# Attention probabilities turned on VectorE and through DRAM, and attended two steps later

## The edit

For steps 11 to 27 TensorE no longer turns the probabilities. VectorE turns their 32 x 32 blocks, the blocks go to DRAM and come back in place, and the pair is attended in step `g+2` instead of `g+1` (pair 27 at the end of step 28). From batch 3 on, y's product stands in step `c = 1` and W_o's in `c = 2`. In the steps `short(g)` (13, 17, 21, 25) the order of products, drains and splits is another. One of the two low parts of a turned pair, and one of the two of the turned tokens in the short steps, is made by GpSimd; two additions of GpSimd move to other steps.

```diff
+        if i >= 3:
+            return [("v", i, ALL_K), ("y", i - 2, range(NT)), ("wo", i - 1, ALL_K), ("w1", i - 2, ALL_K)][c]
...
+        FIRST_BY_DMA, LAST_BY_DMA = 11, LAST - 4
+        def by_dma(g):
+            return FIRST_BY_DMA <= g <= LAST_BY_DMA
+        def attended_late(g):
+            return g == LAST_BY_DMA
+        def attended_in(g):
+            return [k for k in (g - 2, g - 1) if k >= 0 and (k == g - 2) == by_dma(k) and not attended_late(k)]
+        def short(g):
+            return g % PAIRS == 1 and by_dma(g) and by_dma(g - 2)
...
+            def turn_probabilities(g):                       # SyncE
+                k = dma_index(g)
+                aside = prob_aside[k % 2]
...
+                sp.wait_ge(prob_blocks_ready, (k + 1) * 2)
+                for a in range(QUADS):
+                    sp.dma_start(aside[:, :, a, :].rearrange("q r x -> r q x"),
+                                 prob_blocks[a * QUAD:(a + 1) * QUAD, :, :, :, :].rearrange("p q e c j -> p q (e c j)")).then_inc(prob_aside_ready, 16)
+                sp.wait_ge(prob_aside_ready, (k + 1) * QUADS * 16)
+                if 1 <= k and g < LAST_BY_DMA:
+                    sp.wait_ge(pT_hi_done, g * 2)
+                    sp.wait_ge(pT_ready, g * 2)
+                sp.dma_start(turned_home(g).rearrange("p a e c j -> p (a e c j)"), aside.rearrange("q r a x -> (q r) (a x)")).then_inc(prob_turned_ready, 16)
...
+            def pT_lo_of_turned(g, e):                       # GpSimd for e = 1, VectorE for e = 0
+            def hT_lo(n, part):                              # GpSimd, short steps, part 1
+            def pT_hi_of_turned(g, e):                       # ScalarE
...
+            def blocks_of(g, e):                             # VectorE
...
+                dve.wait_ge(prob_ready, g * 2 + e + 1)
+                dve.transpose(prob_blocks[:, :, e, :, :].rearrange("p q c j -> p c q j"),
+                              prob[:, e, :, :, :].rearrange("p m t (q r) -> p (m t) q r", q=QUADS)).then_inc(prob_blocks_ready, 1)
...
+                if by_dma(g):                                # VectorE, ahead of omain and of q's and k's drains
+                    blocks_of(g, 0)
+                    if short(g):
+                        drain("ht", i + 1, 0)
+                    blocks_of(g, 1)
...
             for g in range(1, LAST - 1):                     # TensorE
                 i, c = divmod(g, PAIRS)
-                turn(g - 1)
+                if not by_dma(g - 1):
+                    turn(g - 1)
                 scores(g)
                 qk_phase(g + 2, 0, ALL_K)
+                if c == 2 and short(g - 1):
+                    rows_phase("wo", i - 1, 0, ALL_K[:3])
+                    qk_phase(g + 2, 1, ALL_K[:2])
+                    rows_phase("wo", i - 1, 0, ALL_K[3:])
+                    attend_phase(g - 2, 0)
+                    qk_phase(g + 2, 1, ALL_K[2:3])
+                    attend_phase(g - 2, 1)
+                    qk_phase(g + 2, 1, ALL_K[3:])
+                    product_phase(g, 1)
+                    continue
                 product_phase(g, 0)
-                attend_phase(g - 1, 0)
+                if short(g):
+                    qk_phase(g + 2, 1, ALL_K)
+                    attend_phase(g - 2, 0)
+                    rows_phase("y", i - 2, 1, range(0, 1))
+                    attend_phase(g - 2, 1)
+                    rows_phase("y", i - 2, 1, range(1, NT), swapped=False)
+                    continue
+                for k in attended_in(g):
+                    attend_phase(k, 0)
```

More of the change, by code:

```diff
@@ L68, in finished_in @@
         return (kind, n) if chunks[-1] == (NT if kind == "y" else DC) - 1 else None
-    HALVES_OF_FRONTS = 2 * (sum(3 if n in (0, 1) else 1 for n in range(NB - 2)) + 2)
+    HALVES_OF_FRONTS = 2 * (sum(3 if n in (0, 1) else 2 for n in range(NB - 2)) + 2)
     BEFORE = {}
@@ L121, in adjacency_layers @@
         low = sb("low", [P, 2 * NT])
-        prob = sb("prob", [P, 2, NT, N])
+        prob = sb("prob", [P, 2, NT, NT, P])
         total = sb("total", [P, 2 * NT])
@@ L128, in adjacency_layers, with in_blocks @@
         z = stage[:, 0, 0:NT, :]
+        def in_blocks(tile):
+            return tile.rearrange("p k (s e c j) -> p (k s) e c j", s=2, e=2, j=QUAD)
+        prob_blocks, prob_turned = in_blocks(stage[:, 0, 2:4, :]), in_blocks(stage[:, 1, 2:4, :])
+        prob_aside = nc.dram_tensor("prob_aside", (2, QUADS, QUAD, QUADS, QUADS * QUADS * QUAD // 2), F32).ap()
         h2 = split_pair("h2", [P, NT, D])
@@ L206, in adjacency_layers @@
         h_blocks_ready, h_aside_ready, h_turned_ready = (sem(n) for n in ("h_blocks_ready", "h_aside_ready", "h_turned_ready"))
+        prob_blocks_ready = sem("prob_blocks_ready")
+        prob_turned_ready, prob_aside_ready = sem("prob_turned_ready"), sem("prob_aside_ready")
+        FIRST_BY_DMA, LAST_BY_DMA = 11, LAST - 4
         FIRST_BY_BLOCKS = 4
@@ L216, in half_of, with output_split_in, turned_home, dma_index @@
             return slice(e * HD, (e + 1) * HD)
+        def by_dma(g):
[4 more added lines that the diff above has]
+            return [k for k in (g - 2, g - 1) if k >= 0 and (k == g - 2) == by_dma(k) and not attended_late(k)]
+        def output_split_in(g):
+            return [k for k in (g - 3, g - 2) if k >= 0 and (k == g - 3) == (by_dma(k) and not attended_late(k)) and k != LAST_BY_DMA - 1]
+        def short(g):
+            return g % PAIRS == 1 and by_dma(g) and by_dma(g - 2)
+        def turned_home(g):
+            return prob_blocks if g == LAST_BY_DMA else prob_turned
+        def dma_index(g):
+            return g - FIRST_BY_DMA
+        def turned_by_pe(g):
+            return sum(1 for k in range(g + 1) if not by_dma(k))
         def in_quarters(tile):
@@ L308, in turn_blocks @@
                 sp.dma_start(h_turned.rearrange("p a k t j -> p (a k t j)"), h_aside.rearrange("q r a x -> (q r) (a x)")).then_inc(h_turned_ready, 16)
+            def turn_probabilities(g):
+                k = dma_index(g)
+                aside = prob_aside[k % 2]
+                if k == 0:
+                    for piece in (2, 3):
+                        sp.wait_ge(w_lo["w1"][piece], 1)
+                if k >= 2:
+                    sp.wait_ge(prob_turned_ready, (k - 1) * 16)
+                sp.wait_ge(prob_blocks_ready, (k + 1) * 2)
[7 more added lines that the diff above has]
+                sp.dma_start(turned_home(g).rearrange("p a e c j -> p (a e c j)"), aside.rearrange("q r a x -> (q r) (a x)")).then_inc(prob_turned_ready, 16)
             load_w_after("wo", "wq")
@@ L319, in _ @@
                     load_x(RING - 1)
+                if c == 0 and i >= 3:
+                    store_out(i - 3)
+                if by_dma(g):
+                    turn_probabilities(g)
                 if c == 3 and FIRST_BY_BLOCKS <= i + 2 < NB:
                     turn_blocks(i + 2)
-                if c == 0 and i >= 3:
-                    store_out(i - 3)
                 if c == 0 and i >= 3 and i - 3 + RING < NB:
@@ L365, in weight_lo @@
                                    ALU.subtract).then_inc(w_lo[name][k], 1)
+            def pT_lo_of_turned(g, e):
+                pool.wait_ge(pT_hi_done, g * 2 + e + 1)
+                pool.tensor_tensor(in_quarters(pT[1][:, e, :, :]), turned_home(g)[:, :, e, :, :].rearrange("p a c j -> p c a j"),
+                                   in_quarters(f32(pT[0][:, e, :, :])), ALU.subtract).then_inc(pT_ready, 1)
+            def hT_lo(n, part):
+                pool.wait_ge(hi_done["ht"], count_of(n, part))
+                pool.tensor_tensor(in_quarters(hT[1][:, chunks_of(part), :]), h_chunks(part),
+                                   in_quarters(f32(hT[0][:, chunks_of(part), :])), ALU.subtract).then_inc(drained["ht"], 1)
             def oT_lo(g):
@@ L395, in _ @@
                 i, c = divmod(g, PAIRS)
-                if g >= 2:
-                    oT_lo(g - 2)
+                for k in output_split_in(g):
+                    oT_lo(k)
                 if 2 <= g < 2 + DC:
@@ L406, in _ @@
                     pool.dma_start(b1bias, b1.partition_broadcast(P)).then_inc(b1_loaded, 16)
-                if c == 1 and i >= 3:
-                    h2_lo(i - 2)
+                if by_dma(g - 2) and g - 2 in attended_in(g):
+                    pT_lo_of_turned(g - 2, 1)
                 for e in range(2):
                     pool.wait_ge(rtotal_ready, g * 2 + e + 1)
-                    pool.tensor_tensor(prob[:, e, :, :], prob[:, e, :, :],
-                                       rtotal[:, e * NT:(e + 1) * NT].unsqueeze(2).to_broadcast((P, NT, N)),
+                    pool.tensor_tensor(prob[:, e, :, :, :], prob[:, e, :, :, :],
+                                       rtotal[:, e * NT:(e + 1) * NT].unsqueeze(1).unsqueeze(3).to_broadcast((P, NT, NT, P)),
                                        ALU.mult).then_inc(prob_ready, 1)
+                if c == 0 and i >= 3:
+                    h2_lo(i - 2)
```

(116 more changed lines are left out.)

## What the kernel has to compute

```python
def layer0(x, adj, Wq, bq, Wk, bk, Wv, bv, Wo, bo):       # H = 8 heads of HD = 64
    b, n, d = x.shape
    q = (x @ Wq + bq).reshape(b, n, H, HD)
    k = (x @ Wk + bk).reshape(b, n, H, HD)
    v = (x @ Wv + bv).reshape(b, n, H, HD)
    scores = jnp.einsum('bqhd,bkhd->bhqk', q, k) / jnp.sqrt(jnp.float32(HD))
    scores = scores + (1.0 - adj)[None, None, :, :] * -1000000000.0
    attn = jax.nn.softmax(scores, axis=-1)
    out = jnp.einsum('bhqk,bkhd->bqhd', attn, v).reshape(b, n, d)
    return out @ Wo + bo

def layer1(x, adj, weight, bias):
    y = jnp.einsum('nm,bmd->bnd', adj, x)
    return jnp.einsum('bnd,do->bno', y, weight) + bias

h = jnp.maximum(_layernorm(x), 0.0)
x = x + layer0(h, adj, ...)
h = jnp.maximum(_layernorm(x), 0.0)
x = x + layer1(h, adj, ...)
```

## The kernel as it stood

| | before |
|---|---|
| median of 3 runs | 339.72 us |
| profiled execution, its own time | 339.79 us |
| its span (core 4, the slowest; cores 336.8 to 338.0) | 338.0 us |
| TensorE busy (matmul / weight load) | 332.0 / 313.9 us (98% / 93%) |
| VectorE, ScalarE, GpSimd busy | 242.1, 227.5, 182.5 us |
| granted TensorE clock | 0.999 on core 4, 1.0 on the others |
| chain of waits: TensorE, VectorE, ScalarE, DMA | 89%, 5%, 2%, 2% |
| DMA moved | 19.32 MB, mean 57 GB/s |

### Its profile

One profiled execution on the slowest core, in us unless ns is written; L12 is line 12 of the kernel. 1 busy time (PEld: TensorE's weight loads), 2 busy tenths in 40 slices (PEclk: granted clock), 3 DMA queues, 4 the chain that ended last, 5 costly groups with the idle time before them and its releaser, 6 DMA issues.

```text
span 338.0 us, 10948 instructions; the slowest of 8 cores (336.8 to 338.0 us)
## 1 busy us (share of the span) xinstructions
PE 332.0 (98%) x4511; PEld 313.9 (93%) x4511; DVE 242.1 (72%) x692; ACT 227.5 (67%) x591; POOL 182.5 (54%) x221
## 2 busy tenths in 40 slices
PE   8999999999999999999999999999999999999996
PEld 8899998899899999999999999999999999999885
DVE  3797778688779855988369766698658763668663
ACT  2869777677877676666766677676767756775340
POOL 2364856766398527383284833666263642974340
PEclk9999999999999999999999999999999999999999
DMA  6969400000001062002500034000500000000103
GB/s 174 284 196 198 151 2 2 2 3 4 2 2 33 13 178 64 3 2 64 151 37 3 2 89 164 2 3 2 166 25 2 3 32 33 3 0 2 64 0 126
DMA packets 13833, 19.32 MB, mean 57 GB/s; under 512 B 972, under 2 KB 7640, under 8 KB 13784
## 3 DMA queue, kind: packets, MB, share of 16 engines
q1 hardware_dynamic: 13624, 18.10, 18.3%
q0 software_dynamic: 160, 0.52, 1.1%
HBM read 12.33 MB, written 6.29 MB: 55 GB/s over the span
## 4 chain that ended last, share of the span: by engine, by line
PE 89%; DVE 5%; ACT 2%; DMA 2%; issue 1%; POOL 1%; SPq 0%; POOLq 0%; ACTq 0%; DVEq 0%
PE dense L931 37%; PE dense L875 25%; PE probT L1036 9%; PE score L1017 7%; PE probT L999 4%; DMA stage<-L_gnn_Wq 2%; PE dense L1155 2%; PE score L1155 1%; PE dense L1172 1%; PE probT L854 1%; DVE hT_lo L617 1%; PE dense L1055 1%; DVE pT_lo L617 1%; ACT prob L564 1%; PE score L854 0%
## 5 line engine op out<-in xcount | busy, mean ns | idle before, releaser
L411 POOL TENSOR_TENSOR prob<-prob,rtotal 128x512 f32<-128x512 f32 x64 | 65.8, 1041 | 60.7 <-DVE rtotal L691 60.7
L564 ACT ACTIVATE prob<-logit,low 128x256 f32<-128x256 f32 x128 | 64.3, 505 | 27.4 <-DVE low L744 26.6
L875 PE MATMUL dense<-hT_hi,wq_hi 64*128 64x256 f32 x208 | 58.2, 280 | 0.1
L875 PE MATMUL dense<-hT_hi,wk_hi 64*128 64x256 f32 x208 | 58.2, 280 | 0.0
L875 PE MATMUL dense<-hT_hi,wk_lo 64*128 64x256 f32 x208 | 57.8, 278 | 0.0
L875 PE MATMUL dense<-hT_hi,wq_lo 64*128 64x256 f32 x208 | 57.7, 278 | 0.0
L875 PE MATMUL dense<-hT_lo,wq_hi 64*128 64x256 f32 x208 | 57.6, 277 | 0.0
L875 PE MATMUL dense<-hT_lo,wk_hi 64*128 64x256 f32 x208 | 57.6, 277 | 0.0
L370 POOL TENSOR_TENSOR oT_lo<-omain,oT_hi 128x256 fp32r<-128x256 f32 x32 | 23.7, 740 | 60.0 <-ACT oT_hi L510 60.0
L709 DVE SCALAR_TENSOR_TENSOR omain<-probT,bias_cols,orest 64x256 f32<-64x256 f32 x64 | 30.6, 478 | 34.2 <-ACT orest L506 33.0
L744 DVE CUSTOM_DVE_ANT_0 logit<-score,mask 128x256 f32<-128x256 f32 x128 | 48.5, 416 | 7.0 <-PE score L1017 7.0
(11 more groups left out here) (200 smaller groups left out, 1114.2 us busy)
## 6 DMA issues: line engine op xcount, KB each, us to landing
xr<-x SPq DMA_DIRECT2D x7, 512.0 KB, 3.7
out<-xr SPq DMA_DIRECT2D x7, 512.0 KB, 5.0
h_aside<-h_blocks SPq DMA_DIRECT2D x16, 128.0 KB, 2.7
h<-h_aside SPq DMA_DIRECT2D x4, 512.0 KB, 4.4
stage<-L_gnn_Wq SPq DMA_DIRECT2D x4, 256.0 KB, 6.4
stage<-L_gnn_Wk SPq DMA_DIRECT2D x4, 256.0 KB, 6.5
xr<-L_gnn_Wv SPq DMA_DIRECT2D x2, 512.0 KB, 6.8
stage<-L_gnn_Wo SPq DMA_DIRECT2D x4, 256.0 KB, 4.8
```

The costliest lines, as they stand in the source:

```text
L411: pool.tensor_tensor(prob[:, e, :, :], prob[:, e, :, :], rtotal[:, e * NT:(e + 1) * NT].unsqueeze(2).to_broadcast((P, NT, N)), ALU.mult).t ...
L564: act.activation(prob[:, e, t, :], logit[:, e, t, :], ACT.Exp, bias=low[:, k:k + 1], scale=-1.0, accum_out=total[:, k:k + 1]).then_inc(exp ...
L875: mm = pe.matmul(accs[part][:, 0:N], (wq, wk)[part][s][own, k, cols(c)], hT_of(n // PAIRS)[m][own, k, :], start=(phase == 0 and k == 0 and ...
```

## Expected

The prediction took TensorE to bound the kernel where the change acts: 339.7 - 8.3 saved + 1.7 lost in short steps and at steps 28 and 29 = 333.1 us. It put the likeliest at 332.8 us, range 330.8 to 337.0.

## Measured

Run time went up by 3.8%.

The changed kernel takes 352.69 us (median of four runs, 351.35 to 353.85) against 339.83 us for the kernel before (four runs too): the ratio is 1.0376, 95% interval [1.0338, 1.0414]. It is slower by 12.9 us, where 332.8 us was forecast. The profiled execution took 352.63 us with a span of 350.5 us on core 0 (cores 344.7 to 350.5).

The account below looks back on a forecast made before the run.

Parts of the forecast that it names:

- The saving: On TensorE in steps 11 to 27: dropping the probabilities' turn takes off 17 x 0.49 = 8.3 us.
- No stall from latency: The way through DRAM, some 17 us, lands before the attending two steps on, at 22 to 25 us; no stall.
- The short steps: Four steps of about 7.35 us, where VectorE waits for GpSimd before turning blocks and draining q and k: 0.3 us each.
- The named mechanism: In the short steps VectorE waits for GpSimd's scaling before the block turns, delaying q's and k's drains: 0.3 us each.
- The return to one step: At steps 28 and 29, where the pipeline's delay returns to one step: about 0.5 us lost.
- The named way to a slower kernel: VectorE's wait for GpSimd's scaling holds TensorE 0.8 us in each of 17 steps: 345.0 us; chance of slower 0.08.

## Looking back

### Why the prediction was wrong

**The main cause.** The change is slower by 12.9 us because the new way through DRAM made TensorE wait in two places, and these waits, with what followed them, cost 19.5 us as a mean over the cores, more than the 9.2 us that it saved. First, SyncE issues in program order. At the turn from one batch's four steps to the next it waited for the tokens' blocks to land in DRAM while the probabilities' blocks stood ready; those went out 3.4 us late. VectorE, with one tile for blocks, waited up to 2.2 us for them in the short step that follows (steps 13, 17, 21 and 25), and TensorE waited up to 1.8 us for q and k behind it, 6.9 us over four steps. With only SyncE's order changed, at the same bytes, the kernel took 347.5 instead of 352.7 us. Second, step 28, which returns from two steps' delay to one, took 18.5 us where 11.6 us of work is in it; with only the order of its parts changed it took 14.0 us and the kernel 348.7 us. With both the kernel took 341.0 us, ratio 1.0007 [0.9995, 1.0019]: what was left of the losses (5.7 us behind the short steps, 0.8 us in them, 2.4 us in step 28) is as much as the saving.

**The saving was right.** The forecast took 17 x 0.49 = 8.3 us from TensorE. Undisturbed steps went from 10.65 to 10.11 us, 0.54 each and 9.2 us in all.

**"No stall from latency" failed.** This step compared the length of the way, some 17 us, with the time of the attending that needs it, 22 to 25 us. That comparison was sound: behind the short steps TensorE waited up to 1.8 us for q and k and at most 0.4 us for turned probabilities. (One figure in it was low: issuing the four writes, taken at 1.5 us, took 1.75 us.) But the way has other users. Its block tile is wanted again one step later, and its queue also carries the tokens' blocks, results and inputs, with a wait for each landing. The page before showed these transfers on the same queue, and the diff put them behind each other.

**The short steps were mis-sized.** The forecast gave 0.3 us for each of the four, from VectorE waiting for GpSimd's scaling ahead of the drains. Measured were 2.65 us in the interval behind each, 10.6 us over four. SyncE's order explains about half: with it mended the interval was 11.5 instead of 12.8 us, against 10.1 us of TensorE's work. The named mechanism was in the rest, with a wait of 1.05 us for the scaling, but it was not the limit: with the drains moved ahead of it alone the kernel took 350.1 us, and on top of the two mended orders the kernel took 341.5 us, no less than the 341.0 before. A further move, ScalarE's and GpSimd's parts of the probabilities ahead of the output's, brought 339.0 us. VectorE was then busy 10.5 of 11.25 us there; how much of the last 1.1 us is load was not settled.

**The return to one step was mis-sized too.** The forecast gave 0.5 us for steps 28 and 29, where the delay goes from two steps back to one. Measured were 6.9 and 1.2 us. The late pair can only be split once the pair before it has been attended, in the same step, and then needs ScalarE, VectorE, TensorE, ScalarE and VectorE in turn, with q, k, h2 and an output queued among them. The forecast gave its 0.5 us without a working of this order. With ScalarE's and VectorE's parts of the late pair moved ahead, and one of them given to GpSimd, the losses fell to 2.4 us in step 28 and nothing in step 29.

**The clock was left out.** The forecast took TensorE at full clock throughout. Behind a wait of 1.75 us it ran at a granted clock of 0.52, and 24 matmuls took 2.85 instead of 1.42 us. The mean granted clock over the cores was 0.985, and 1.000 once both orders were mended; leaving out the last few us of the run, it fell to about half only behind short steps with step 28 mended, and only in and right behind step 28 with SyncE's order mended. The two mended orders together gave 11.7 us where singly they gave 5.2 and 4.0; that the clock makes the difference was not shown apart. The Trainium skill, "TensorE: Matmul & The Clock Gate", section "What's actually happening", states two levels, 1.2 and 2.4 GHz, set by how busy the engine has been; the trace agrees, with 0.51 and 0.52 in the stretches behind the waits. A third reading that lies between these levels, 0.81, stood in one execution on two cores over their last 47 us; no wait explains it.

**The named way to a slower kernel missed too.** It had TensorE wait 0.8 us in each of 17 steps for VectorE's drains. The full steps had no wait at all, 10.11 us each; the loss sat in four intervals and at one end.

### What to carry to other kernels

When work goes from a full engine to a way through DRAM, draw up for the way what you would for an engine: every instruction in the issuing queue's program order, every wait for a landing that stands between, and when each tile is wanted again by its writer, not only by its last reader. Put the wait for a landing as late as its reader allows, behind whatever else can be issued. Where a pipeline changes its depth, price that one step by the order of every engine in it, and reckon with a stalled TensorE losing clock on top.

### What the runs showed of the hardware

- A wait of 1.75 us was followed by a fall of the granted clock in one short step and not in another of the same run: intervals of 13.61 and 12.50 us on the same core. Cores with equal instructions ended 344.7 to 350.5 us into the run, the earliest at a mean granted clock of 0.995, the latest at 0.981. With both orders mended a wait of 1.6 us in step 28 was followed by no fall on any of the eight cores.
- Issuing the same four writes of 128 KB took 1.75 us on a quiet queue and 3.38 us behind two transfers of 512 KB in flight. With SyncE's order changed they still took 2.99 us, behind the tokens' four writes and one transfer of 512 KB.
- VectorE and GpSimd slow each other on subtractions of two SBUF tiles. With both orders mended, core 5, VectorE's timeline:

```profile
208.65 1.15 DVE L805 TENSOR_TENSOR pT_lo<-stage,pT_hi 128x512 fp32r<-128x512 f32 x1
...
217.56 0.69 DVE L805 TENSOR_TENSOR pT_lo<-stage,pT_hi 128x512 fp32r<-128x512 f32 x1
```

and GpSimd's:

```profile
207.94 1.30 POOL L438 TENSOR_TENSOR pT_lo<-stage,pT_hi 128x512 fp32r<-128x512 f32 x1
...
217.71 1.69 POOL L438 TENSOR_TENSOR pT_lo<-stage,pT_hi 128x512 fp32r<-128x512 f32 x1 [0.30 <-ACT pT_hi L592]
```

The one that starts second pays: VectorE 1.15 instead of 0.69 us, or GpSimd 1.69 instead of 1.30 us. Over the eight cores of this run the medians are 1.13 us where VectorE starts second (64 times) and 1.68 us where GpSimd does (40 times). The Trainium skill, "GPSIMD Engine Reference", section "Specifications", says that GpSimd shares its SBUF interfaces with VectorE, with contention for VectorE's instructions of two SBUF inputs; the trace agrees, by these rows. Giving half of a split to GpSimd thus gave back part of what it took off VectorE, wherever VectorE starts second.
